# Ternary weights by scaling and rounding in place and a sign pass, instead of a sign pass and a compare-and-multiply

## The chip, the cores and the metric

The kernel runs on the 8 cores of one Trainium2 chip. Each core computes one batch row (512 tokens of width 512), and no core talks to another. The time is device microseconds of the slowest core.

## What is computed

One decoder block: self-attention (16 heads, 8 key heads), cross-attention to a context of 64 rows, and a feed-forward part with quantised weights. Only the last one is touched:

```python
def weight_quant(w):
    scale = jnp.clip(jnp.mean(jnp.abs(w)), EPS)
    q = jnp.clip(jnp.round(w / scale), -1.0, 1.0) * scale
...
xq = act_quant(fwht(x)); wq = weight_quant(w)
return jnp.einsum('bsh,oh->bso', xq, wq)
```

It is applied to `w_gate`, `w_up` (2048x512) and `w_down` (512x2048). The kernel keeps the ternary values -1, 0 and 1 as fp8 (`gate_w`, `up_w`, `down_w`) and applies the scale later (`wsc`).

## The kernel before

Each engine has its own hand-written program, and semaphores tie the five together. An engine runs its program strictly in order, so the place of a call in the lists at the end of each engine's block is its place in time.

The three ternary weights share one staging tile, `wst` (128 x 8192 fp32, 32 KB of each partition). It is worked in four quarters of 128x2048. For weight n (0 gate, 1 up, 2 down) and a quarter:

1. SyncE loads the quarter (`load_ffn`, L260). For n above 0 the load waits until the same quarter of the weight before is no longer needed (`ternary`, L266).
2. ScalarE writes the signs of the quarter to the fp8 tile (`signs`, L848 to L853) and then its absolute values over `wst`, with their row sum to `wabs` (`sums`, L855 to L859).
3. When all four sums are there, TensorE adds them over the partitions (`sum_weights`, L453), and VectorE makes the mean and half of it, `wthr` (`thresholds`, L1102).
4. VectorE makes `(|w| > wthr) * sign` (`ternary`, L1112 to L1116) and frees the quarter.

Where this lies in the run:

- Signs and sums of gate stand on ScalarE beside the 32 score blocks whose row maxima are taken (`SIGNS_BESIDE`, `SUMS_BESIDE`). VectorE makes the first two gate quarters just before the 32 exponentials and the other two between the additions of probabilities (L1382 to L1387).
- The exponentials (L876 to L884, tile `pt`, six buffers) need scores of TensorE (L495, two PSUM buffers, each free again when its exponential is read), and from the seventh on also the additions that POOL (`low_sum`) and VectorE (`high_sum`, L1160 to L1172) make of the earlier ones. TensorE weighs the values with them (L508) and adds `psum` for the denominators (L525).
- Up's signs and sums follow the last exponential on ScalarE; its ternary passes stand on VectorE between the steps of the cross-attention, the first after `latent_low(1)` (L1399 to L1411). `latent_low` (L1198) makes `qc_lo`, which `rope_queries` of TensorE waits for.
- Down's signs and sums are on ScalarE in the cross-attention. Its ternary passes are on VectorE: two ahead of the feed-forward loop and two in its first round (L1448, L1459).
- In that loop (token tiles t = 0 to 3) VectorE scales the gate (`scaled_gate`), ScalarE takes the Silu (`ffn_silu`), VectorE multiplies (`hidden`), and beside it the next tiles are rotated and rounded (`ffn_xt` and `ffn_intT` on ScalarE, `ffn_xt_low` and `ffn_scales` on VectorE).

Of the kernel before, what the change touches and what calls it, by code (L numbers as in the profile page):

```python
# [12 lines left out]
P = 128  # L13
# [13 lines left out]
HP = H // 2  # L27
# [26 lines left out]
SIGNS_BESIDE = [3, 11, 15, 22]  # L54
SUMS_BESIDE = [8, 12, 17, 25]
# [25 lines left out]
signs wabs wtot_ps wtot ternary  # L81
# [8 lines left out]
def block_kernel(nc, x, seg, ctxT, wq, wk, wv, wo, wkvc, wdq, wuqT, wqr, wuk, wkr2, wkrs2, wuv, wox,  # L90
                 gateT, upT, downT, had, rope_self, rope_cross, krope, iota, ident, out):
    ctx = ExitStack()
    with ctx:
# [59 lines left out]
        wthr = place("wthr", [P, 3], F32)  # L153
# [190 lines left out]
        def _(pe):  # L344
# [440 lines left out]
            sum_weights(1)  # L785
# [44 lines left out]
        def _(act):  # L830
# [17 lines left out]
            def signs(n, quarter):  # L848
# [4 lines left out]
                act.activation(w, wst[:, cols], ACT.Sign, saturate=False).then_inc(sems["signs"], 1)  # L853

            def sums(n, quarter):  # L855

                act.wait_ge(sems["signs"], 4 * n + quarter + 1)
                cols = slice(F * quarter, F * (quarter + 1))
                act.activation(wst[:, cols], wst[:, cols], ACT.Abs, accum_out=wabs[:, n, quarter:quarter + 1]  # L859
                               ).then_inc(sems["wabs"], 1)  # L860

            def signs_and_sums(n, quarter):
                signs(n, quarter)
                sums(n, quarter)
# [112 lines left out]
            for n in range(32):  # L977
# [18 lines left out]
                elif n in SIGNS_BESIDE:  # L996
                    signs(0, SIGNS_BESIDE.index(n))
# [6 lines left out]
            signs_and_sums(1, 0)  # L1004
            signs_and_sums(1, 1)
# [3 lines left out]
            signs_and_sums(1, 2)  # L1009
            for half in range(2):  # L1010
                for t in (2 * half, 2 * half + 1):
                    evacuate_xt(4 + t, 4 + t % 2, xT[:, :, t * P:(t + 1) * P])
                if half:
# [4 lines left out]
                    signs_and_sums(1, 3)  # L1018
# [3 lines left out]
            for p in range(HP):  # L1022
                act.copy(vp_hi[:, p, :], vp[:, p, :]).then_inc(sems["vp_hi"], 1)  # L1023
# [3 lines left out]
            signs_and_sums(2, 0)  # L1027
            cross_exp(0)
            signs_and_sums(2, 1)
            cross_exp(1)  # L1030
            signs_and_sums(2, 2)
# [3 lines left out]
            signs_and_sums(2, 3)  # L1035
# [8 lines left out]
            for t in range(NT + 3):  # L1044
                if t < NT:
                    ffn_silu(t, (0, 1))
                if t >= 3:
# [5 lines left out]
                if t < NT:  # L1053
                    ffn_silu(t, (2, 3))
                if t + 2 < NT:
# [7 lines left out]
        def _(dve):  # L1063
# [38 lines left out]
            def thresholds(n):  # L1102
# [6 lines left out]
                step(dve.tensor_scalar(wthr[:, n:n + 1], wsc[:, n:n + 1], 0.5, None, ALU.mult))  # L1109
                settle()  # L1110

            def ternary(n, quarter):  # L1112

                cols = slice(F * quarter, F * (quarter + 1))
                w = ternary_w[n][:, :, :].rearrange("p c n -> p (c n)")[:, cols]
                dve.scalar_tensor_tensor(w, wst[:, cols], wthr[:, n:n + 1], w, ALU.is_gt, ALU.mult, saturate=False  # L1116
                                         ).then_inc(sems["ternary"], 1)
# [163 lines left out]
            def hidden(t, g):  # L1281
# [4 lines left out]
                if t > 2 and g == 0:  # L1286
                    dve.wait_ge(sems["had2_ps"], FG * (t - 2))
                dve.tensor_tensor(hid[t % 3][:, 4 * g:4 * g + 4, :].rearrange("p u q -> p (u q)"), sgate[:, n % 2, :],  # L1288
# [122 lines left out]
            ternary(1, 3)  # L1411
# [16 lines left out]
            ternary(2, 0)  # L1428
# [5 lines left out]
            ternary(2, 1)  # L1434
# [3 lines left out]
            for t in range(NT + 3):  # L1438
# [7 lines left out]
                if t < NT:  # L1446
                    if t == 0:
                        ternary(2, 3)  # L1448
# [7 lines left out]
                if t < NT:  # L1456
                    hidden(t, 1)
                    if t == 0:
                        ternary(2, 2)  # L1459
# [217 lines left out]
```

## Time and profile before

| | us |
|---|---|
| median of 3 runs (lowest, highest) | 370.01 (369.51, 370.4) |
| span of the profiled execution, slowest core (core 5) | 369.6 |
| spans of the eight cores | 361.8 to 369.6 |
| TensorE busy | 328.1 (89%) |
| VectorE busy | 269.2 (73%) |
| ScalarE busy | 162.3 (44%) |
| POOL busy | 145.4 (39%) |
| chain that ended last, by engine | PE 47%, DVE 24%, DMA 12%, issue 8%, POOL 4%, ACT 2% |

The busy times are of core 5 over its whole span. PE is TensorE (PEld its weight loads), DVE is VectorE, ACT is ScalarE, POOL is GpSimd and SP is SyncE. A number such as L1116 is a line of the kernel; times are microseconds from the start of the span unless marked ns. The engine that sets the pace changes from stage to stage, so the totals have to be read stage by stage.

### The profile page before, as it was taken

Reading aid. Unit: us, or ns where it says so; the run is one execution under the profiler, and the core shown is the slowest. Engines: PE = TensorE matmul, PEld = TensorE weight load, DVE = VectorE, ACT = ScalarE, POOL = GpSimd, SP = SyncE. Lnnn points to the kernel's source line nnn. Section 1 sums busy time; section 2 is a strip of 40 time slices with the busy share of each in tenths; the row PEclk is TensorE's granted clock in tenths of the full one; section 3 lists DMA queues with packets and bytes.
Section 4 is the critical chain, followed back from the end, with each engine's and each line's share of the span. In section 5 each row is a group of like instructions: output and inputs, shape, how many; then the busy total and the mean of one; then the engine's idle time right before and its main releaser. Section 6 shows DMA issues by size and latency. Waiting matters only on the chain.

```text
span 369.6 us, 5058 instructions; the slowest of 8 cores (361.8 to 369.6 us)
## 1 busy us (share of the span) xinstructions
PE 328.1 (89%) x2014; PEld 233.1 (63%) x2014; DVE 269.2 (73%) x354; ACT 162.3 (44%) x198; POOL 145.4 (39%) x106
## 2 busy tenths in 40 slices
PE   6999609999999799999999999998999767778795
PEld 6888407895535233333477777887889757776472
DVE  3578005547788989964456797796979999999962
ACT  2611111237464646667645553653253423335442
POOL 2286120001001836730625691504103748859300
PEclk9888855556888778868999999999999998989989
DMA  6999999099940450304100074040000000000001
GB/s 185 295 299 192 179 260 350 29 115 204 321 146 0 166 180 0 113 3 110 31 2 0 15 214 116 0 115 0 0 3 2 2 1 2 2 0 30 0 30 57
DMA packets 17222, 34.82 MB, mean 94 GB/s; under 512 B 1872, under 2 KB 6480, under 8 KB 15920
## 3 DMA queue, kind: packets, MB, share of 16 engines
q1 hardware_dynamic: 16672, 33.46, 34.5%
q0 software_dynamic: 528, 1.05, 0.9%
q8 instruction: 16, 0.26, 0.3%
q14 instruction: 6, 0.05, 0.1%
HBM read 28.67 MB, written 1.05 MB: 80 GB/s over the span
## 4 chain that ended last, share of the span: by engine, by line
PE 47%; DVE 24%; DMA 12%; issue 8%; POOL 4%; ACT 2%; SPq 1%; ACTq 0%; DVEq 0%; POOLq 0%
PE ps L558 6%; PE ps L477 5%; DMA ks<-parts 5%; PE ps L560 4%; PE ps L559 4%; DMA wox_sb<-in_wox 4%; PE ps L435 3%; PE ps L591 2%; PE ps L550 2%; DVE sg L1277 2%; DVE gmax L1316 2%; PE ps L379 2%; PE ps L592 2%; PE ps L525 2%; PE ps L508 2%
## 5 line engine op out<-in xcount | busy, mean ns | idle before, releaser
L1142 DVE TENSOR_REDUCE negmax<-ps 128x2 f32<-128x1024 f32 x32 | 38.6, 1223 | 40.0 <-PE ps L477 39.6
L477 PE MATMUL ps<-ks,qs 96*128 96x512 f32 x64 | 30.6, 586 | 12.0 <-issue 12.0
L883 ACT ACTIVATE pt<-ps 128x1024 f32<-128x1024 f32 x32 | 31.6, 1023 | 22.1 <-PE ps L495 12.8
L477 PEld LDWEIGHTS ps<-ks,qs 96*128 96x128 f32 x64 | 14.6, 269 | 22.2 <-issue 15.4
L1564 POOL TENSOR_TENSOR psum<-pt,pt 128x1024 f32<-128x1024 f32 x4 | 12.2, 3044 | 40.3 <-ACT pt L883 27.5
L495 PEld LDWEIGHTS ps<-qs,ks 98*128 98x128 f32 x64 | 12.6, 228 | 21.4 <-ACT pt L883 18.7
L495 PE MATMUL ps<-qs,ks 98*128 98x512 f32 x64 | 23.8, 492 | 2.4 <-ACT pt L883 2.2
L669 PE MATMUL ps<-had_sb,hid 128*128 128x128 f32 x128 | 19.3, 312 | 7.4 <-DVE hid L1288 3.4
L669 PEld LDWEIGHTS ps<-had_sb,hid 128*128 128x128 f32 x128 | 17.8, 222 | 8.7 <-DVE hid L1288 3.7
L859 ACT ACTIVATE wst<-wst 128x2048 f32<-128x2048 f32 x12 | 23.0, 1914 | 0.3
L654 PE MATMUL ps<-fqT,gate_w 128*128 128x128 bf16 x256 | 17.8, 225 | 4.5 <-DVE sg L1277 4.4
L508 PE MATMUL ps<-pt,vw 128*32 128x512 f32 x128 | 21.3, 744 | 0.0
L929 ACT ACTIVATE sgate<-sg 128x512 f32<-128x512 f32 x16 | 10.0, 632 | 24.5 <-DVE sg L1277 24.5
L1572 POOL TENSOR_TENSOR vp_lo<-vp,vp_hi 128x512 fp32r<-128x512 f32 x8 | 17.1, 2167 | 7.7 <-ACT vp_hi L1023 7.7
L654 PEld LDWEIGHTS ps<-fqT,gate_w 128*128 128x128 fp8e4 x256 | 15.7, 101 | 5.9 <-issue 5.8
L1586 POOL TENSOR_TENSOR ex<-ex,xrec 128x1024 f32<-128x1024 f32 x4 | 9.5, 2393 | 22.2 <-DVE xrec L1234 22.2
L654 PE MATMUL ps<-fqT,up_w 128*128 128x128 bf16 x256 | 17.8, 225 | 0.0
L1181 DVE RECIPROCAL rcp<-ps 128x512 f32<-128x512 f32 x4 | 13.4, 3350 | 5.1 <-PE ps L525 5.1
L1543 POOL DMA_DIRECT2D had_sb<-in_had x1 | 1.0, 1003 | 40.2 <-DMA qs<-parts 40.2
L1604 POOL TENSOR_TENSOR hid_b<-hid 128x512 f32<-128x512 f32 x8 | 14.3, 1786 | 6.2 <-DVE hid L1288 5.9
L534 PE MATMUL ps<-wo_sb,aT 128*128 128x512 f32 x32 | 16.0, 664 | 0.0
L654 PEld LDWEIGHTS ps<-fqT,up_w 128*128 128x128 fp8e4 x256 | 15.8, 101 | 0.0
(191 smaller groups left out, 860.3 us busy)
## 6 DMA issues: line engine op xcount, KB each, us to landing
wst<-in_gateT SPq DMA_DIRECT2D x4, 1024.0 KB, 21.8
wox_sb<-in_wox SPq DMA_DIRECT2D x8, 512.0 KB, 12.6
wst<-in_upT SPq DMA_DIRECT2D x4, 1024.0 KB, 5.7
wst<-in_downT SPq DMA_DIRECT2D x4, 1024.0 KB, 6.6
qs<-parts SPq DMA_DIRECT2D x12, 256.0 KB, 12.9
wuqT_sb<-in_wuqT SPq DMA_DIRECT2D x1, 1536.0 KB, 13.7
ks<-parts SPq DMA_DIRECT2D x6, 256.0 KB, 13.5
xcur<-in_x SPq DMA_DIRECT2D x4, 256.0 KB, 5.0
```

Source lines behind the costliest of these rows:

```text
L477: mm = pe.matmul(ps[:, b0 + u, :], qs[0:96, h + u, t * P:(t + 1) * P], ks[0:96, h // 2, :], start=True, stop=True)
L495: mm = pe.matmul(ps[:, b0 + u, :], ks[0:98, pair, kt * P:(kt + 1) * P], qs[0:98, 2 * pair + u, :], start=True, stop=True)
L508: mm = pe.matmul(ps[HD * strip:HD * (strip + 1), b, :], vw[:, kt, g * HD:(g + 1) * HD], pt[(8 * c + 2 * kt + strip // 2) % 6][:, 512 * (st ...
L534: mm = pe.matmul(ps[:, t + 2, :], aT[:, c, t * P:(t + 1) * P], wo_sb[:, c, :], start=c == 0, stop=c == KC - 1)
L558: pe.matmul(to, a, b, start=start, stop=False)
L559: pe.matmul(to, a, b_lo, start=False, stop=False)
L654: mm = pe.matmul(ps[:, b, u * P:(u + 1) * P], w[:, c, f:f + P], fqT[:, t % 2, c, :], start=c == 0, stop=c == KC - 1)
L669: mm = pe.matmul(ps[:, b, u * P:(u + 1) * P], hid[t % 3][:, 4 * g + u, :], had_sb[:, 0, 0:P].bitcast(F32), start=True, stop=True)
L859: act.activation(wst[:, cols], wst[:, cols], ACT.Abs, accum_out=wabs[:, n, quarter:quarter + 1]).then_inc(sems["wabs"], 1)
L883: act.activation(pt[j % 6][:, :], ps[:, b0:b0 + 2, :].rearrange("p b q -> p (b q)"), ACT.Exp, scale=SELF_SCALE).then_inc(sems["probs"], 1)
L1142: dve.tensor_reduce(negmax[:, t, h:h + 2], ps[:, b0:b0 + 2, :], AX.X, ALU.max, negate=True).then_inc(sems["smax"], 1)
L1572: pool.tensor_tensor(to, whole, hi.bitcast(F32), ALU.subtract).then_inc(sems[name + "_lo"], 1)
```

## The change

ScalarE's first pass over a quarter now only sums the absolute values: it reads `wst`, writes to the fp8 tile (where the values are overwritten later) and leaves `wst` as it was. VectorE then computes `w / scale + 12582912` in place in fp32, which rounds to an integer, and ScalarE's second pass takes the sign of that minus the constant (a bias of one value per partition) and writes the ternary weight. `wthr` gives way to a reciprocal, `winv`. So each quarter still has two passes on ScalarE and one on VectorE; the two-operand pass of VectorE becomes a one-operand one, and the second ScalarE pass comes after it. The calls are placed anew.

```diff
-SIGNS_BESIDE = [3, 11, 15, 22]
-SUMS_BESIDE = [8, 12, 17, 25]
+SUMS_BESIDE = [3, 11, 15, 22]
+SIGNS_AFTER = [4, 8, 12, 16]
+UP_SUMS_AFTER = [24, 28]
...
             for t in range(2):
                 project_out(t, (KC - 1,))
+            sum_weights(1)
             for t in range(2, NT):
                 project_out(t, range(KC))
...
             latent_queries(1)
-            sum_weights(1)
...
+            def sums(n, quarter):
                 act.wait_ge(sems[f"in_ffn{quarter}"], 16 * (n + 1))
...
+                act.activation(w, wst[:, cols], ACT.Abs, saturate=False, accum_out=wabs[:, n, quarter:quarter + 1]
+                               ).then_inc(sems["wabs"], 1)
+            def signs(n, quarter):
+                act.wait_ge(sems["scaled"], 4 * n + quarter + 1)
...
+                act.activation(w, wst[:, cols], ACT.Sign, bias=unmagic[:, :], saturate=False).then_inc(sems["ternary"], 1)
...
             for j in range(2 * H):
                 exponentials(j)
...
+                if j in SIGNS_AFTER:
+                    signs(0, SIGNS_AFTER.index(j))
+                elif j in UP_SUMS_AFTER:
+                    sums(1, UP_SUMS_AFTER.index(j))
-            signs_and_sums(1, 0)
-            signs_and_sums(1, 1)
+            sums(1, 2)
+            sums(1, 3)
...
-            signs_and_sums(1, 2)
...
-                    signs_and_sums(1, 3)
...
-            for p in range(HP):
-                act.copy(vp_hi[:, p, :], vp[:, p, :]).then_inc(sems["vp_hi"], 1)
+            for quarter in range(4):
+                signs(1, quarter)
+                for p in (2 * quarter, 2 * quarter + 1):
+                    act.copy(vp_hi[:, p, :], vp[:, p, :]).then_inc(sems["vp_hi"], 1)
...
-            signs_and_sums(2, 0)
+            sums(2, 0)
...
                     ffn_silu(t, (0, 1))
+                if t == 0:
+                    signs(2, 0)
+                    signs(2, 1)
...
                     ffn_silu(t, (2, 3))
+                if t == 0:
+                    signs(2, 2)
+                    signs(2, 3)
...
+            def scaled(n, quarter):
+                dve.wait_ge(sems["wabs"], 4 * n + 4)
                 cols = slice(F * quarter, F * (quarter + 1))
-                dve.scalar_tensor_tensor(w, wst[:, cols], wthr[:, n:n + 1], w, ALU.is_gt, ALU.mult, saturate=False
-                                         ).then_inc(sems["ternary"], 1)
+                dve.tensor_scalar(wst[:, cols], wst[:, cols], winv[:, n:n + 1], MAGIC, ALU.mult, ALU.add
+                                  ).then_inc(sems["scaled"], 1)
...
             thresholds(0)
-            ternary(0, 0)
-            ternary(0, 1)
+            for quarter in range(4):
+                scaled(0, quarter)
             for n in range(2 * KC - 1):
                 sum_probabilities(n)
-                if n in (0, 3):
-                    ternary(0, 2 + n // 3)
...
             ln_normalise(7, xcur[:, 3, :])
+            thresholds(1)
+            for quarter in range(4):
+                scaled(1, quarter)
             latent_low(0)
             rotate_queries(0)
             latent_low(1)
-            thresholds(1)
-            for quarter in range(2):
-                ternary(1, quarter)
             mask_and_centre(0)
-            ternary(1, 2)
...
-            ternary(1, 3)
```

`scaled(2, q)` takes the place of `ternary(2, q)` on VectorE: quarters 0 and 1 ahead of the feed-forward loop, 2 and 3 in its first round. POOL gets one memset more at the start.

## Rows read from the trace of the kernel before

**Rows 1.** Windows: length, busy time (instructions) of PE, PEld, DVE, ACT, POOL, clock, DMA, GB/s
```profile
115.00:170.00 55.00, 50.40 (x245) 17.29 (x244) 46.21 (x27) 36.29 (x37) 30.40 (x10) 0.77 0.23 78
170.00:192.40 22.40, 21.65 (x80) 11.73 (x78) 12.61 (x20) 11.53 (x13) 8.39 (x10) 0.91 0.25 59
192.40:275.00 82.60, 81.61 (x466) 65.03 (x466) 66.14 (x102) 38.78 (x49) 33.66 (x20) 1.00 0.18 52
275.00:350.00 75.00, 59.84 (x716) 52.87 (x714) 73.45 (x113) 30.12 (x43) 48.70 (x30) 0.95 0.01 5
```

**Rows 2.** Tile `wst`: passes on it, duration ns min/median/max, first and last start
```profile
L859 ACT ACTIVATE wst<-wst x12: 1910/1913/1922, 74.2 to 248.4; 128x2048 f32<-128x2048 f32 x12
...
L1116 DVE SCALAR_TENSOR_TENSOR gate_w<-wst,wthr,gate_w x4: 2340/3396/4467, 116.3 to 145.1; 128x2048 fp8e4<-128x2048 f32 x4
...
L1116 DVE SCALAR_TENSOR_TENSOR up_w<-wst,wthr,up_w x4: 2257/3231/3379, 206.8 to 237.0; 128x2048 fp8e4<-128x2048 f32 x4
...
L1116 DVE SCALAR_TENSOR_TENSOR down_w<-wst,wthr,down_w x4: 2337/2342/2352, 263.0 to 283.6; 128x2048 fp8e4<-128x2048 f32 x4
```

**Rows 3.** Three lines of VectorE with one tensor operand: duration ns min/median/max
```profile
L1083 DVE TENSOR_SCALAR xn<-xcur,mv,rstd x12: 514/542/547, 7.6 to 277.9; 128x512 f32<-128x512 f32 x12
...
L1264 DVE TENSOR_SCALAR gdiag<-ident_f,fs x4: 277/763/1266, 268.3 to 301.8; 128x128 f32<-128x128 f32 x4
...
L1339 DVE TENSOR_SCALAR f2q<-fv x2: 694/694/694, 350.3 to 359.4; 128x1024 bf16<-128x1024 f32 x2
```

**Rows 4.** ScalarE's timeline among the exponentials: start, us, instruction, idle before and releaser
```profile
120.23 1.94 ACT L883 ACTIVATE pt<-ps 128x1024 f32<-128x1024 f32 x2 [0.91 <-PE ps L495]
...
126.51 2.95 ACT L883 ACTIVATE pt<-ps 128x1024 f32<-128x1024 f32 x3 [2.27 <-DVE psum L1172]
...
138.33 3.94 ACT L883 ACTIVATE pt<-ps 128x1024 f32<-128x1024 f32 x4 [0.98 <-POOL psum L1564]
```

**Rows 5.** TensorE's timeline: in the exponentials, ahead of the rotary queries, in the feed-forward
```profile
127.58 0.81 PE L495 MATMUL ps<-qs,ks 98*128 98x512 f32 x2 [1.95 <-ACT pt L883]
...
145.27 1.26 PE L525 MATMUL ps<-psum,ones 128*32 128x512 f32 x8 [0.49 <-DVE psum L1163]
...
191.23 1.09 PE L362 MATMUL ps<-ident_f,xn 128*128 128x128 f32 x8
192.46 0.35 PE L558 MATMUL ps<-qc,wqr_hi 128*128 128x256 f32 x1
...
306.00 1.49 PE L654 MATMUL ps<-fqT,gate_w 128*128 128x128 bf16 x16 [2.14 <-DVE sg L1277]
...
310.31 1.06 PE L654 MATMUL ps<-fqT,up_w 128*128 128x128 bf16 x16
```

**Rows 6.** VectorE's timeline: start of the exponentials, around `latent_low(0)`, first feed-forward round
```profile
116.34 6.74 DVE L1116 SCALAR_TENSOR_TENSOR gate_w<-wst,wthr,gate_w 128x2048 fp8e4<-128x2048 f32 x2
123.00 3.39 DVE L1172 TENSOR_TENSOR psum<-pt,pt 128x1024 f32<-128x1024 f32 x1
...
188.65 0.55 DVE L1083 TENSOR_SCALAR xn<-xcur,mv,rstd 128x512 f32<-128x512 f32 x1 [0.75 <-POOL rstd L1498]
...
191.74 0.42 DVE L1202 TENSOR_TENSOR qc_lo<-ps,qc 64x256 fp32r<-64x256 f32 x1 [0.59 <-ACT qc L1021]
...
278.95 2.34 DVE L1116 SCALAR_TENSOR_TENSOR down_w<-wst,wthr,down_w 128x2048 fp8e4<-128x2048 f32 x1
...
281.81 0.68 DVE L1268 TENSOR_TENSOR xT_lo<-ps,xT 128x512 fp32r<-128x512 f32 x1
```

**Rows 7.** POOL's timeline at the start of the exponentials
```profile
118.50 2.42 POOL L1564 TENSOR_TENSOR psum<-pt,pt 128x1024 f32<-128x1024 f32 x1 [27.47 <-ACT pt L883]
```

**Rows 8.** ScalarE's timeline in the first feed-forward round
```profile
275.39 1.28 ACT L929 ACT_TABLE_LOAD   x1
...
279.07 0.63 ACT L929 ACTIVATE sgate<-sg 128x512 f32<-128x512 f32 x1 [0.92 <-DVE sg L1277]
...
280.23 0.60 ACT L838 CAST xT<-ps 128x512 fp32r<-128x512 f32 x1
```

More of the change, by code:

```diff
@@ L80 @@
 kv_ps kv kr_ps kr kd kT_ps kT vT_ps vT ak_ps ak vo_ps vo
-signs wabs wtot_ps wtot ternary
+magic wabs wtot_ps wtot scaled ternary
 smax_ps smax nms nmt_ps nmt st_ps probs low_sum high_sum pv den at wo_ps x1
@@ L152, in block_kernel @@
         wsc = place("wsc", [P, 3], F32)
-        wthr = place("wthr", [P, 3], F32)
+        winv = place("winv", [P, 3], F32)
+        unmagic = place("unmagic", [P, 1], F32)
         kvT = place("kvT", [P, LK], F32)
@@ L852, in signs @@
                 w = ternary_w[n][:, :, :].rearrange("p c n -> p (c n)")[:, cols]
-                act.activation(w, wst[:, cols], ACT.Sign, saturate=False).then_inc(sems["signs"], 1)
-            def sums(n, quarter):
-                act.wait_ge(sems["signs"], 4 * n + quarter + 1)
-                cols = slice(F * quarter, F * (quarter + 1))
[L859 to L864, printed above, removed]
+                act.activation(w, wst[:, cols], ACT.Abs, saturate=False, accum_out=wabs[:, n, quarter:quarter + 1]
+                               ).then_inc(sems["wabs"], 1)
+            def signs(n, quarter):
+                act.wait_ge(sems["scaled"], 4 * n + quarter + 1)
+                if n == 0 and quarter == 0:
+                    act.wait_ge(sems["magic"], 1)
+                act.wait_ge(sems["wabs"], 4 * n + quarter + 1)
+                cols = slice(F * quarter, F * (quarter + 1))
+                w = ternary_w[n][:, :, :].rearrange("p c n -> p (c n)")[:, cols]
+                act.activation(w, wst[:, cols], ACT.Sign, bias=unmagic[:, :], saturate=False).then_inc(sems["ternary"], 1)
             def values(t):
@@ L995, in _ @@
                     maxima(0)
-                elif n in SIGNS_BESIDE:
-                    signs(0, SIGNS_BESIDE.index(n))
                 elif n in SUMS_BESIDE:
@@ L1021, in _ @@
                     act.copy(qc[m][:, 256 * half:256 * half + 256], ps[0:(P, QC1)[m], 6 + m, 0:256]).then_inc(sems["qc"], 1)
-            for p in range(HP):
-                act.copy(vp_hi[:, p, :], vp[:, p, :]).then_inc(sems["vp_hi"], 1)
+            for quarter in range(4):
+                signs(1, quarter)
+                for p in (2 * quarter, 2 * quarter + 1):
+                    act.copy(vp_hi[:, p, :], vp[:, p, :]).then_inc(sems["vp_hi"], 1)
             act.wait_ge(sems["den"], KC)
-            signs_and_sums(2, 0)
+            sums(2, 0)
             cross_exp(0)
-            signs_and_sums(2, 1)
+            sums(2, 1)
             cross_exp(1)
-            signs_and_sums(2, 2)
+            sums(2, 2)
             cross_evacuate(0)
@@ L1034, in _ @@
             cross_exp(2)
-            signs_and_sums(2, 3)
+            sums(2, 3)
             cross_exp(3)
@@ L1108, in thresholds @@
                 settle()
[L1109 removed]
+                step(dve.reciprocal(winv[:, n:n + 1], wsc[:, n:n + 1]))
                 settle()
[L1112 removed]
+            def scaled(n, quarter):
+                dve.wait_ge(sems["wabs"], 4 * n + 4)
                 cols = slice(F * quarter, F * (quarter + 1))
[L1115 to L1117 removed]
+                dve.tensor_scalar(wst[:, cols], wst[:, cols], winv[:, n:n + 1], MAGIC, ALU.mult, ALU.add
+                                  ).then_inc(sems["scaled"], 1)
             def rotate(j):
@@ L1287, in hidden @@
                     dve.wait_ge(sems["had2_ps"], FG * (t - 2))
+                elif t == 2 and g == 0:
+                    dve.wait_ge(sems["ternary"], 12)
                 dve.tensor_tensor(hid[t % 3][:, 4 * g:4 * g + 4, :].rearrange("p u q -> p (u q)"), sgate[:, n % 2, :],
@@ L1427, in _ @@
             thresholds(2)
-            ternary(2, 0)
+            scaled(2, 0)
             residual2(2)
@@ L1433, in _ @@
             ffn_ln(2)
-            ternary(2, 1)
+            scaled(2, 1)
             ffn_scales(1)
@@ L1447, in _ @@
                     if t == 0:
-                        ternary(2, 3)
+                        scaled(2, 2)
                     hidden(t, 0)
@@ L1458, in _ @@
                     if t == 0:
-                        ternary(2, 2)
+                        scaled(2, 3)
                     scaled_gate(t, 3)
```

2 lines of the change are left out of this document (1 added, 1 removed).

## The prediction

> **What bounds the kernel now.** I read the windows by stage first, because the kernel changes its pace-setter four times, then the timelines of the engines where the change puts or takes work. Four stages matter [rows 1]. In the exponentials (115 to 170 us) TensorE is busy 50.4 of 55.0 us, but ScalarE has only 55.0 - 36.3 = 18.7 us to spare and TensorE and ScalarE work hand in hand: each waits for the other's last piece. From 170 to 192.4 TensorE is busy 21.65 of 22.4. From 192.4 to 275 it is busy 81.61 of 82.6 us at a granted clock of 1.00: nothing that VectorE saves there can shorten it, and whatever holds TensorE up for a microsecond lengthens it by one. From 275 to 350 VectorE is busy 73.45 of 75.0 us and sets the pace, while ScalarE has much room on average (30.12 busy) but stands in a chain with VectorE. Of the twelve ternary passes of VectorE [rows 2], those of gate lie in the first stage, those of up and two of down in the TensorE-bound one, and only two of down in the VectorE-bound one.
>
> **The new VectorE pass.** Its form isn't in the trace at this size. The nearest are one-operand passes from SBUF: 1024 elements took 0.694 us and 512 with two pointer operands 0.542 [rows 3]. Twice the first is 1.39 us for 2048 elements, and on the line through both (0.152 us for 512 more) it is 1.00; I take 1.3 us as nearer to the first, whose size is half of the new pass and which pays its fixed part once. The two-operand pass of today takes 2.34 when alone [rows 2]; this is my upper bound for the new one too, should it not get the speed of one operand. So a pass saves 1.04 us. Twelve save 12.5 us of VectorE's time, but only two of them where VectorE is bound. A cost stays: beside a busy POOL a gate pass takes up to 4.47 instead of 2.34, 2.1 more, near the length of the POOL instruction that runs (2.42) [rows 2, 7]; and a short one-operand instruction takes 1.27 instead of 0.28 [rows 3]. So a shorter pass can still wait for a whole POOL instruction.
>
> By the Trainium skill (VectorE: DVE Perf Modes, "The perf-mode tier table") a one-operand fp32 pass of 2048 from SBUF takes 1227 ns, and its GPSIMD page (GPSIMD Engine Reference, "Specifications") says that this form contends with GpSimd for SBUF; with 1.23 in place of 1.3 the sum below would be 0.4 us smaller. Its page ScalarE: Activation LUTs ("What ACT_TABLE_LOAD costs") adds about 93 ns for a pointer operand, so that a sign pass would take 2.0 us; no row here has this pass with a pointer.
>
> **ScalarE.** The number of its passes is unchanged: 12 sums at 1.91 and 12 signs at about the same [rows 2]; they move. Ahead of 115 us half of gate's passes go; ScalarE isn't what ends there, so I cost that at nothing (below nothing by at most 0.3 us). In the exponentials four sign passes (7.6 us) and two sums of up come in. In the cross-attention, four sign passes of down go (7.6 us, TensorE-bound, worth nothing), and signs of up come before the `vp_hi` copies; POOL's `vp_lo` then starts 2 us later but isn't asked for until 20 us after it ends. In the first feed-forward round four sign passes come in.
>
> **Exponentials: +3.5 us (0 to +6).** (a) VectorE has four passes in a row where it had two: from 116.34, 4 x 1.2 = 4.8, so 121.2 if POOL leaves it alone; but POOL starts at 118.50 [rows 6, 7] and the third and fourth pass each wait for a POOL instruction (1.2 + 2.1), so 123 to 125.8 where it was 123.0. The addition L1172 behind them, which released the exponential at 126.51 [rows 4, 6], comes 0 to 2.7 us later or up to 1.6 earlier. (b) A sign pass after exponentials 4, 8, 12 and 16 delays the next exponential by 1.9. After 4, that is hidden by the wait until 126.51 [rows 4], in which TensorE stood 1.95 [rows 5]. A pair of exponentials takes ScalarE 1.94 [rows 4] and one of the sixteen pairs takes TensorE 50.4 / 16 = 3.15 [rows 1], so ScalarE has 1.2 in hand for each pair, and an exposed sign pass costs from 1.9 - 1.2 = 0.7 to the whole 1.9. I take 0.7 after 8; 1.4 after 12, where the next exponentials of the old order came without a pause from 138.33 on [rows 4] and nothing is in hand; and 1.2 after 16. That is 3.3. (c) The two gate passes among the additions are gone: the last ran from 145.1 to 147.4 [rows 2], while the denominators that VectorE's next addition waited for were done at 146.5 [rows 5], so -0.8. (d) The two sums of up come where ScalarE has 1.2 in hand for each pair; between 0 and 0.9 each, together 1.0. 3.3 - 0.8 + 1.0 = 3.5. The upper end adds the 2.7 of (a), the lower end has all four sign passes in ScalarE's 18.7 spare microseconds.
>
> **Latent queries: +3.4 us (0 to +8), and +1.5 for the clock (0 to +2.5).** This is the new wait. The four `scaled(1, q)` now stand on VectorE ahead of `latent_low(0)`. VectorE ends `ln_normalise(7)` at 188.65 + 0.55 = 189.2 [rows 6], the scale takes 0.6, and 4 passes at 1.25 (they overlap a little) end at 194.8. `qc_lo`, which was ready at 191.74 + 0.42 = 192.16 [rows 6], comes at 194.8 + 0.8 = 195.6. TensorE ended its transposes at 192.32 and began the rotary queries at 192.46 [rows 5], so it had nothing in hand and now stands 3.4 us, with all that is queued behind it: `rope_queries(0)`, `latent_queries(1)`, the cross-attention. As the stage behind is TensorE-bound to 275, all of it stays in the time. At 2.34 a pass it would be 4 x 1.05 = 4.2 more. After a gap of 2.14 us in the feed-forward, 16 matmuls took 1.49 us where 16 of the same shape took 1.06 once the clock was back, and this lasted from 306.0 to 310.3, in which three such groups, at 0.9 apiece, would have needed 2.7: 1.6 lost [rows 5]. A gap of 3.4 us at the full clock (1.00, the 2.4 GHz level) should bring the same, 1.5.
>
> **Cross-attention: 0.** VectorE is free of four passes of up, 12 us of busy time [rows 2], but TensorE's 81.6 busy microseconds stay [rows 1]. What would cost is a bound that moves past TensorE; none is near, as POOL and ScalarE are busy for under half.
>
> **Feed-forward: +1.9 us (-2.1 to +4).** VectorE's two passes there give back 2 x 1.04 = 2.1. But `signs(2, 0)` and `signs(2, 1)` stand on ScalarE between the Silu at 279.07 and the copy to `xT3` at 280.23 [rows 8]: 3.9 us. That copy then ends at 284.7 rather than 280.8, and VectorE, which reaches `ffn_xt_low(2)` (281.81 before [rows 6]) at 280.7, waits for it 4.0 us with the gate scaling, the hidden products and `ffn_scales(2)` queued behind. 4.0 - 2.1 = 1.9. The other two signs delay the rounding of tile 2 to 293.6, in time for what VectorE then does. VectorE is bound, so 1.9 stays to the end; `ffn_down` needs the weights only 40 us later.
>
> **The sum.** 369.6 + 3.5 + 3.4 + 1.5 + 0 + 1.9 = 379.9 for the profiled span. The median lies 0.4 above it, so 380.3.
>
> **Rivals.** (1) Faster: the relief of VectorE wins. If the passes at 116 end before POOL's additions pile up, the addition L1172, which took 3.39 beside POOL [rows 6], ends up to 4 us earlier, the sign passes fit in ScalarE's spare time, and the feed-forward keeps its -2.1: 369.6 - 4.0 + 3.4 - 2.1 = 366.9, 367.3 as a median. It decides once exponentials and feed-forward give more than the 3.4 of the latent queries. For it speaks the 18.7 us; against it, that two more contended passes stand there. (2) The sign passes cost nothing and VectorE's gain in the feed-forward is just eaten: 369.6 + 3.4 = 373.0, 373.4 as a median. (3) The change doesn't do what it says: the one-operand pass runs at the two-operand speed, 2.34. Then 4.2 more in the latent queries, 2.1 more in the feed-forward and 2 more in the exponentials: 388.6. The 0.694 for 1024 speaks against. (4) Sign isn't at hand beside Silu on ScalarE. The trace shows one table load before the first Silu, 1.28 us [rows 8], and copies served behind it without another, but no sign; switching there and back twice would be four loads, 5.1 us, all in the chain of the first round: 385.4.
> The Trainium skill (ScalarE: Activation LUTs, "What ACT_TABLE_LOAD costs") gives 2.66 us for a whole switch, which would make rival (4) 10.6 us, and its section "Table sets: the hidden batching unit" says that cheap functions are in every set, which makes it unlikely.
>
> **How the numbers follow.** Forecast (all three stages lose, 376 to 386): 0.64. Rival (1) 0.12, (2) 0.12, (3) 0.05, (4) 0.07. The range 371.5 to 387.0 leaves out (1) and (3), 0.17. Low is rival (2) with 2 us of gain in the exponentials; high is the forecast with the upper ends of the exponentials (2.5) and of the feed-forward (2.1) and 2 more in the latent queries. A difference of 0.2% (0.7 us) is about what a measurement of this kernel can tell. Faster has rival (1), 0.12, and 0.02 of the tails; same 0.04; slower 0.82.
>
> **What would show it.** In the profile after: `wst<-wst` on VectorE at 1.2 to 1.4 us alone and up to 3.5 beside POOL; TensorE idle for some 3.4 us ahead of L558 at about 196 (plus the shift), released by VectorE's `qc_lo`; in the feed-forward VectorE idle 4 us ahead of `xT_lo`, released by ScalarE; ScalarE's spare time in the exponentials down from 18.7 us by some 8. Wrong would be the whole if TensorE doesn't wait at `qc_lo`, if the window 115 to 170 isn't longer, or if more than two table loads appear.

## The result, and the profile after

The changed kernel takes 388.06 us (median of 4 runs, 387.21 to 391.31) against 370.2 for the kernel before in the same session: 1.0485 times as long, 95% interval 1.0432 to 1.0537. The prediction was 380.3 with a range of 371.5 to 387.0. The sign is right, the time lies above the range. The profiled execution took 387.21; its longest span is core 0 with 385.5, where core 5 of before had 369.6.

The page of after shows every engine with less busy time than the kernel before had on its slowest core, and yet a longer run:

```profile
PE 325.8 (85%) x2014; PEld 233.0 (60%) x2014; DVE 252.3 (65%) x354; ACT 161.1 (42%) x198; POOL 136.7 (35%) x107
```

VectorE did give back 269.2 - 252.3 = 16.9 us of busy time, and the run is longer all the same. To see where the time went I cut every core's run at the same five points of the work: the first exponential, the first matmul of the output projection, the first rotary-query matmul, the first gate matmul and the last write of the result. These are medians of the eight cores, in us:

| | first exponential at | exponentials | output projection, latent queries | cross-attention | feed-forward |
|---|---|---|---|---|---|
| before | 114 | 52.9 | 22.9 | 82.6 | 89.5 |
| after | 113 | 58.0 | 24.3 | 89.8 | 91.3 |
| difference | -1 | +5.1 | +1.4 | +7.2 | +1.8 |
| predicted | 0 | +3.5 | +3.4 | +1.5 (clock) | +1.9 |

The last four differences make 15.5 us. The surprise is the cross-attention, where the change gives TensorE no work. The passes themselves are as long as I took them to be. Tile `wst` in core 0 of after (durations ns min/median/max), which answers to [rows 2]:

```profile
L1126 DVE TENSOR_SCALAR wst<-wst,winv x12: 1278/1280/3406, 116.2 to 300.5; 128x2048 f32<-128x2048 f32 x12
...
L866 ACT ACTIVATE up_w<-wst,unmagic x4: 2002/2004/2004, 219.9 to 228.7; 128x2048 fp8e4<-128x2048 f32 x4
```

1.28 us where the old pass took 2.34, but still up to 3.41 beside POOL. By the Trainium skill (VectorE: DVE Perf Modes, "The perf-mode tier table") such a pass takes 1227 ns; the trace has 1280. The sign pass with its bias read through a pointer takes 2.00, 0.09 more than the sign pass of before without one (1.91, L853 of before). By the Trainium skill (ScalarE: Activation LUTs, "What ACT_TABLE_LOAD costs") a pointer operand adds about 93 ns; the trace agrees.

The windows of core 0 by stage, which answer to [rows 1] (same columns):

```profile
115.00:170.00 55.00, 41.90 (x200) 14.49 (x200) 41.23 (x26) 40.65 (x40) 29.64 (x10) 0.88 0.22 78
170.00:192.40 22.40, 21.57 (x95) 9.95 (x96) 11.78 (x18) 8.78 (x10) 8.24 (x10) 1.00 0.20 59
192.40:275.00 82.60, 78.56 (x428) 62.38 (x427) 47.10 (x79) 32.48 (x41) 25.01 (x19) 0.90 0.18 51
275.00:350.00 75.00, 61.88 (x698) 56.37 (x698) 66.31 (x112) 33.06 (x45) 37.67 (x27) 0.96 0.01 1
```

In the third window the granted clock is 0.90, where [rows 1] has 1.00. VectorE's timeline at the latent queries and in the first feed-forward round (start, us, instruction, idle before) answers to [rows 6]:

```profile
116.21 9.12 DVE L1126 TENSOR_SCALAR wst<-wst,winv 128x2048 f32<-128x2048 f32 x4
125.25 3.37 DVE L1182 TENSOR_TENSOR psum<-pt,pt 128x1024 f32<-128x1024 f32 x1
...
192.57 0.55 DVE L1093 TENSOR_SCALAR xn<-xcur,mv,rstd 128x512 f32<-128x512 f32 x1 [0.75 <-POOL rstd L1507]
193.61 4.87 DVE L1126 TENSOR_SCALAR wst<-wst,winv 128x2048 f32<-128x2048 f32 x4
198.40 0.74 DVE L1212 TENSOR_TENSOR qc_lo<-ps,qc 128x256 fp32r<-128x256 f32 x2
...
298.71 0.69 DVE L1278 TENSOR_TENSOR xT_lo<-ps,xT 128x512 fp32r<-128x512 f32 x1 [3.81 <-ACT xT L840]
```

All three predicted waits are there: `qc_lo` comes behind four scaling passes, VectorE stands 3.81 us at `xT_lo` for ScalarE, and the first addition L1182 starts at 125.25, within the 123 to 125.8 of the prediction. TensorE's timeline in core 0 of after shows what hangs on `qc_lo`, and answers to [rows 5]:

```profile
195.15 1.09 PE L364 MATMUL ps<-ident_f,xn 128*128 128x128 f32 x8
199.35 0.36 PE L560 MATMUL ps<-qc,wqr_hi 128*128 128x256 f32 x1 [3.10 <-issue]
...
205.31 0.58 PE L560 MATMUL ps<-qc,wqr_hi 64*128 64x256 f32 x1
205.70 0.41 PE L561 MATMUL ps<-qc_lo,wqr_hi 64*128 64x256 f32 x1
205.91 0.41 PE L562 MATMUL ps<-qc,wqr_lo 64*128 64x256 f32 x1
...
213.75 5.88 PE L552 MATMUL ps<-xT,wdq_sb 128*128 128x128 f32 x32
```

The same place in core 5 of before:

```profile
194.61 0.38 PE L558 MATMUL ps<-qc,wqr_hi 128*128 128x256 f32 x1
...
195.16 0.38 PE L558 MATMUL ps<-qc,wqr_hi 64*128 64x256 f32 x1
...
201.17 4.28 PE L550 MATMUL ps<-xT,wdq_sb 128*128 128x128 f32 x32
```

Three matmuls of the rotary queries go by in 0.94 us in after (the next three start at 206.25, and 206.25 - 205.31 = 0.94) and in 0.55 in before (194.61 to 195.16). The whole of `rope_queries(0)` takes 213.75 - 199.35 = 14.4 us in place of 8.7, and `latent_queries(1)` behind it 5.88 in place of 4.28: 7.3 us together, which is the 7.2 of the table. The windows of core 0 around it show the granted clock:

```profile
192.00:196.20 4.20, 4.20 (x33) 3.52 (x32) 3.52 (x7) 1.09 (x3) 0.54 (x1) 1.00 0.01 4
196.20:199.40 3.20, 0.10 (x2) 0.08 (x1) 2.94 (x4) 2.60 (x4) 1.46 (x1) 1.00 0.00 0
199.40:206.00 6.60, 6.60 (x24) 5.12 (x24) 2.27 (x6) 0.00 (x0) 3.63 (x2) 0.55 0.00 0
206.00:214.00 8.00, 8.00 (x27) 5.98 (x27) 3.17 (x9) 0.00 (x0) 0.00 (x0) 0.50 0.00 0
214.00:217.00 3.00, 3.00 (x14) 2.78 (x15) 0.61 (x2) 0.00 (x0) 0.00 (x0) 0.50 0.00 0
217.00:224.00 7.00, 7.00 (x45) 5.32 (x43) 0.84 (x2) 4.71 (x6) 1.49 (x2) 0.99 0.08 23
```

TensorE is idle for 3.1 us, then busy without a pause from 199.4 to 217, and for nearly all of that stretch the clock is at 0.50, the 1.2 GHz level. The other cores show the same: behind the gap the clock stood at 0.50 for about 17 us in five cores, whose cross-attention took 89.7 to 89.8 us, and for about 20 us in three, which took 90.9 to 91.3.

Rivals (3) and (4) of the prediction are settled by this trace alone. The pass isn't at the two-operand speed; that rival (3) had 388.6 us, next to the measured 388.06, is chance, since its cause is absent. And ScalarE of core 0 has two table loads in the whole run, as before:

```profile
0.73 1.28 ACT L961 ACT_TABLE_LOAD   x1 [0.73 <-PEq L1680]
...
289.45 1.28 ACT L931 ACT_TABLE_LOAD   x1
```

Down's sign passes ran from 293.7 to 304.9 between the Silus, so Sign ran beside Silu without a switch. Left to test: that the stall causes the slow clock and the slow clock the 7.2 us; what the parts of the exponentials' loss are; and whether the feed-forward's loss is the two signs ahead of `xT`.

### The profile page after: what moved, and what is told of

Its sections match the earlier page's. It is cut to its first block, busy times and chain, and to the rows that moved or that the text cites. A ratio compares the mean times of both kernels' runs of the same rounds, so it can differ in the third digit from the quotient of the medians.

```text
span 385.5 us, 5074 instructions; the slowest of 8 cores (374.2 to 385.5 us)
## 1 busy us (share of the span) xinstructions
PE 325.8 (85%) x2014; PEld 233.0 (60%) x2014; DVE 252.3 (65%) x354; ACT 161.1 (42%) x198; POOL 136.7 (35%) x107
## 4 chain that ended last, share of the span: by engine, by line
PE 49%; DVE 23%; DMA 10%; issue 9%; ACT 5%; POOL 3%; SPq 0%; ACTq 0%; DVEq 0%; POOLq 0%
PE ps L560 7%; PE ps L479 5%; PE ps L562 5%; PE ps L561 5%; DMA wox_sb<-in_wox 4%; DMA ks<-parts 4%; PE ps L437 3%; DVE wst L1126 3%; PE ps L552 3%; DVE hid_b L1313 2%; PE ps L497 2%; PE ps L510 2%; DVE sg L1287 2%; PE ps L593 2%; DVE gmax L1329 2%
## 5 line engine op out<-in xcount | busy, mean ns | idle before, releaser
L497 PEld LDWEIGHTS ps<-qs,ks 98*128 98x128 f32 x64 | 11.5, 214 | 33.0 <-ACT pt L885 26.6
L510 PE MATMUL ps<-pt,vw 128*32 128x512 f32 x128 | 19.2, 676 | 0.0
L1126 DVE TENSOR_SCALAR wst<-wst,winv 128x2048 f32<-128x2048 f32 x12 | 19.1, 1634 | 0.1
L1582 POOL TENSOR_TENSOR vp_lo<-vp,vp_hi 128x512 fp32r<-128x512 f32 x8 | 11.0, 1404 | 20.3 <-ACT vp_hi L1027 20.3
L560 PE MATMUL ps<-qc,wqr_hi 128*128 128x256 f32 (+1 forms) x32 | 15.0, 470 | 3.1 <-issue 3.1
L1204 DVE TENSOR_TENSOR xc<-ps,ropex_sb 128x256 f32<-128x256 f32 x16 | 6.8, 425 | 16.1 <-PE ps L562 16.1
L1596 POOL TENSOR_TENSOR ex<-ex,xrec 128x1024 f32<-128x1024 f32 x4 | 7.6, 1903 | 27.4 <-DVE xrec L1244 27.4
L1614 POOL TENSOR_TENSOR hid_b<-hid 128x512 f32<-128x512 f32 x8 | 13.2, 1653 | 9.1 <-DVE hid L1301 8.7
```

Source lines behind the costliest of these rows:

```text
L497: mm = pe.matmul(ps[:, b0 + u, :], ks[0:98, pair, kt * P:(kt + 1) * P], qs[0:98, 2 * pair + u, :], start=True, stop=True)
L510: mm = pe.matmul(ps[HD * strip:HD * (strip + 1), b, :], vw[:, kt, g * HD:(g + 1) * HD], pt[(8 * c + 2 * kt + strip // 2) % 6][:, 512 * (st ...
L560: pe.matmul(to, a, b, start=start, stop=False)
L1126: dve.tensor_scalar(wst[:, cols], wst[:, cols], winv[:, n:n + 1], MAGIC, ALU.mult, ALU.add).then_inc(sems["scaled"], 1)
```

## The experiments

The kernel before was timed again beside each group of experiments (medians of 367.4, 370.11 and 368.85 us), so times are compared by their ratio to it. The stages are of one profiled execution each. The exponentials vary most from one execution to the next: with the same code in that stage, their medians were 58.0, 58.6, 58.5, 60.2 and 58.6 us (after and experiments 1, 2, 4 and 5), so a difference of about 1 us there means little.

### 1. The scaling passes of up behind `latent_low(1)`

```diff
             thresholds(1)
-            for quarter in range(4):
-                scaled(1, quarter)
             latent_low(0)
...
             latent_low(1)
+            for quarter in range(4):
+                scaled(1, quarter)
```

> The changed kernel with one move: the four scaling passes of up stand behind latent_low(1) instead of ahead of latent_low(0). Theory: in the changed kernel TensorE stands 3.0 us ahead of the rotary queries and then runs until the cross scores at the lower clock, so that the stretch from the first rotary query to the first gate matmul is 89.8 us instead of 82.6; both come from the passes ahead of latent_low(0). So the stall goes to under 1 us and the stretch back to about 82.6: 388.1 - 3.0 - 7.2 = 378 us. Rival (the lower clock has another cause, such as what ScalarE and POOL now do there): only the 3.0 us go, 385. Rival (the passes are wanted early, since the loads of down hang on them): under 2 us.

377.76 us, 1.0283 of before [1.0235, 1.0332]; against after's 1.0485 that is 2.0% or 7.5 us less. Output projection and latent queries 20.9 (after 24.3), cross-attention 82.6 on all eight cores (89.8). The window of core 0 from the first rotary query on:

```profile
195.00:204.00 9.00, 8.87 (x50) 6.67 (x48) 5.32 (x15) 2.76 (x4) 4.72 (x2) 1.00 0.00 0
```

Without the stall the clock stays at 1.00 and the 7.2 us are gone. The two stages give 10.6 us; some 3 of them didn't arrive in the kernel's time (378 expected beside 370.2 is 1.021, and 1.0283 came). Exponentials (58.6) and feed-forward (92.1) of this run are 0.6 and 0.8 longer in the medians; where the rest went was not shown. The 0.8 is no effect of the move: in every run a core's feed-forward takes one of two lengths some 1.6 us apart (91.3 or 92.9 in after), and the median depends on how many cores take which.

### 2. The stall kept, but filled with work for TensorE

```diff
             pe.wait_ge(sems["in_wqr"], 32)
+            warm_up(14, 1)
             rope_queries(0)
```

> The changed kernel with 14 small matmuls on TensorE (128 columns, about 3 us) ahead of the first rotary query, where it waits for qc_lo anyway. It tells the wait from what the clock does after it. Theory: the wait stays at about 3 us, but the clock doesn't fall, and the stretch behind is 82.6 instead of 89.8 us: 388.1 - 7.2 = 381 us. Rival (the slow stretch isn't from the idle TensorE): no change, 388. Rival (the added matmuls last longer than the wait): up to 2 us of the gain lost, 383.

382.36 us, 1.0307 [1.0191, 1.0422]; the interval is wide, so the stages have to decide. `qc_lo` is as late as in after and the latent stage as long (24.4), but the cross-attention takes 82.6 on all eight cores. Core 0:

```profile
195.00:199.00 4.00, 4.00 (x34) 3.54 (x33) 3.58 (x7) 1.15 (x3) 0.28 (x1) 1.00 0.00 0
199.00:202.00 3.00, 3.00 (x29) 2.97 (x28) 2.88 (x4) 2.54 (x4) 1.32 (x1) 1.00 0.00 0
202.00:209.00 7.00, 7.00 (x41) 5.32 (x39) 4.12 (x11) 0.00 (x0) 3.78 (x2) 1.00 0.00 0
209.00:217.00 8.00, 8.00 (x51) 6.07 (x50) 2.77 (x8) 2.30 (x3) 0.00 (x0) 1.00 0.01 2
```

This parts the two costs: matmuls of no use in the gap (`warm_up`) leave the wait where it was and take away only the slow clock. So the clock is 7.2 us and the wait by itself about 3 (the latent stage has 24.4 here and 20.9 in experiment 1), and the failed term of the prediction is the clock's.

### 3. Gate's sign passes cut short in the exponentials

Only 128 of 2048 columns of each gate sign are done, so most of gate's weights are not ternary here; this leaves out ScalarE's time.

```diff
+                m = 128 if n == 0 else F
+                act.activation(w[:, 0:m], wst[:, cols][:, 0:m], ACT.Sign, bias=unmagic[:, :], saturate=False
+                               ).then_inc(sems["ternary"], 1)
```

> The changed kernel, where the four sign passes of gate among the exponentials write 128 of 2048 columns each (the rest of the gate weights isn't made), so that each takes some 0.4 us instead of 2.0. The stage of the exponentials grew from 54.9 to 60.8 us. Theory (ScalarE's sign passes hold up the exponentials): 3.3 of the 5.9 us go, 384.5. Rival (the four scaling passes of VectorE beside POOL hold them up, the addition they release came at 128.7 instead of 126.4): under 1 us goes, 387.5. Rival (both overlap, each hides behind the other): 1 to 2.5 us, 386.

384.23 us, 1.045 [1.0387, 1.0513]; exponentials 56.2, 1.8 less than after's 58.0, where the theory had 3.3. It is the second rival that came: the sign passes and the scaling passes overlap, and neither holds this stage alone. The timeline of ScalarE in after shows why:

```profile
120.53 2.00 ACT L866 ACTIVATE gate_w<-wst,unmagic 128x2048 fp8e4<-128x2048 f32 x1
...
128.74 1.94 ACT L885 ACTIVATE pt<-ps 128x1024 f32<-128x1024 f32 x2 [3.93 <-DVE psum L1182]
```

Here ScalarE stands 3.93 us for VectorE's first addition, which itself waited behind 9.12 us of scaling passes; where before had 2.27 [rows 4]. The sign passes lie partly in the shadow of that.

### 4. Down's sign passes spread over the feed-forward's start

```diff
             ffn_xt(0)
+            signs(2, 0)
             ffn_xt(1)
...
             ffn_intT(0)
+            signs(2, 1)
...
                     ffn_silu(t, (0, 1))
-                if t == 0:
-                    signs(2, 0)
-                    signs(2, 1)
```

The other two follow `ffn_xt(2)` and `ffn_round(2)`.

> The changed kernel, where the four sign passes of down stand where ScalarE is idle (behind ffn_xt(0), behind ffn_intT(0), behind ffn_xt(2), behind ffn_round(2)) instead of two and two behind the Silus of the first round. Theory (the two passes ahead of ffn_xt(2) hold VectorE 3.8 us, and the 2.1 us that the shorter passes give back are hidden by that): the feed-forward part gets 3.5 to 4 us shorter, 384.3. Rival (VectorE's order behind makes up for the wait): under 1 us, 387.5.

383.3 us, 1.0424 [1.0372, 1.0476], 0.6% less than after; feed-forward 87.5, 3.8 less than after and 2.0 less than before. In core 0 the `xT_lo` that waited 3.81 us now follows with no wait:

```profile
289.02 0.68 DVE L1301 TENSOR_TENSOR hid<-sgate,ps 128x512 f32<-128x512 f32 x1
289.74 0.69 DVE L1278 TENSOR_TENSOR xT_lo<-ps,xT 128x512 fp32r<-128x512 f32 x1
```

The wait of the prediction's term is thus measured, 3.8 (predicted 4.0). The 2.0 left over against before is what two shorter passes on the engine that sets the pace should give (predicted 2.1); no run changes their length alone.

### 5. Both moves together

The edits of 1 and 4.

> The low parts first (as in e1_low_first) and down's sign passes spread (as in e4_down_signs_spread) together. Stages from the first exponential to the end were 52.9, 22.9, 82.6 and 89.5 us before (median of the cores) and should now be 58, 21, 82.6 and 87.5. Theory (the stages are independent, the exponentials alone are left as a loss): 58 + 21 + 82.6 + 87.5 = 249.1 against 247.9 before, so 1 us or so slower than before in the sum of the stages, ratio about 1.005 to 1.01. Rival (the stages share something, a stall comes back elsewhere): 3 us or more above.

373.67 us (10 runs), 1.0073 [1.0032, 1.0113]. Stages 58.6, 21.5, 82.6, 88.4. In the stages the two gains add up, and what is left over before is the exponentials. In the kernel's time they gave more together (4.1%) than the two runs apart (2.0% and 0.6%); part of that is experiment 4's longer exponentials (60.2), the rest was not traced.

### 6. and 7. Two parts of the exponentials, from experiment 5

Experiment 6 puts `scaled(0, 2)` and `scaled(0, 3)` back among VectorE's additions, where the old passes stood:

```diff
-SIGNS_AFTER = [4, 8, 12, 16]
+SIGNS_AFTER = [4, 8, 12, 20]
...
-            for quarter in range(4):
-                scaled(0, quarter)
+            scaled(0, 0)
+            scaled(0, 1)
             for n in range(2 * KC - 1):
                 sum_probabilities(n)
+                if n in (0, 3):
+                    scaled(0, 2 + n // 3)
```

> As e5_both, with the third and fourth scaling pass of gate on VectorE back between the additions of probabilities (where the ternary passes stood before) and its fourth sign pass after exponential 20. In the changed kernel four passes in a row lasted from 116.2 to 125.3 us beside POOL, and the addition behind them came late. Theory (VectorE's queue beside POOL costs what the sign passes don't explain): the exponentials go from 58 to 56 us. Rival (the sign passes and sums on ScalarE are all of it): 58 stays, or longer, as each pass waits for POOL wherever it stands.

369.41 us, 0.9995 [0.9954, 1.0036]; exponentials 55.7, 2.9 less than in experiment 5. So two scaling passes cost 2.9 us more at the head of the stage than among the additions (the fourth sign pass moved too, from behind exponential 16 to behind 20).

Experiment 7 takes the two sums of up behind the last exponential:

```diff
-                elif j in UP_SUMS_AFTER:
-                    sums(1, UP_SUMS_AFTER.index(j))
+            sums(1, 0)
+            sums(1, 1)
```

> As e5_both, with up's first two sums behind the last exponential instead of after exponentials 24 and 28. I had costed them at 1.0 us together; in the changed kernel TensorE stood 1.3 and 1.8 us behind them. Theory: the exponentials get 2 to 3 us shorter (58 to 55.5), and the stage behind doesn't grow, as ScalarE waits there for the load of wqr. Rival (the waits are overlapped): 1 us. Rival (the sums are then late for the sum over the partitions that stands amid the output projection): what is gained comes back in that stage.

369.39 us, 1.0 [0.9957, 1.0043]; exponentials 56.0, so the two sums cost 2.6 us and not the 1.0 of the prediction, with no cost where they went (the latent stage takes 21.3). Each of the two brings the kernel to the time of before.

### 8. All of gate's weight work ahead of the exponentials

From experiment 7: the sums earlier, the mean at once, and scaling and signs beside the score blocks whose maxima are taken.

```diff
-SUMS_BESIDE = [3, 11, 15, 22]
+SUMS_BESIDE = [3, 5, 7, 9]
+SIGNS_BESIDE = [15, 17, 20, 23]
+SCALED_BESIDE = [14, 16, 18, 20]
...
-            sum_weights(0)
+                if n == 13:
+                    sum_weights(0)
...
+                elif n in SIGNS_BESIDE:
+                    signs(0, SIGNS_BESIDE.index(n))
...
-                if j in SIGNS_AFTER:
-                    signs(0, SIGNS_AFTER.index(j))
...
-            thresholds(0)
-            for quarter in range(4):
-                scaled(0, quarter)
+                if n == 13:
+                    thresholds(0)
+                if n in SCALED_BESIDE:
+                    scaled(0, SCALED_BESIDE.index(n))
```

> The one-operand scheme placed by what the runs say: as e7_up_sums_behind, and gate made wholly beside the row maxima (sums after score blocks 3, 5, 7, 9, the sum over the partitions after 13, scaling passes after 14 to 20, sign passes after 15 to 23), where POOL has nothing to do and VectorE and ScalarE wait for TensorE. Nothing of gate is left among the exponentials. Theory: the exponentials go to 52.9 us or a little under (before has four contended passes of VectorE there), the time ahead of them doesn't change, and the sum is 52 + 21 to 23 + 82.6 + 87.5 = 243 to 245, 3 to 5 us faster than before (ratio 0.99). Rival (the added passes delay the maxima and with them the start of the exponentials): the gain ahead is lost, ratio 1.0. Rival (the exponentials' loss has another cause): exponentials stay at 55 or more, ratio 1.0 to 1.01.

362.47 us (361.69 to 363.22), 0.9784 [0.9741, 0.9828]: faster than both kernels, by 1.7 to 2.6% than before. The exponentials take 45.7, much less than the theory's 52.9 or a little under, and their first starts at 113 as in after. VectorE's timeline in core 0 shows the passes between the maxima, each in a place where the maxima partly waited for TensorE anyway:

```profile
90.80 1.23 DVE L1155 TENSOR_REDUCE negmax<-ps 128x2 f32<-128x1024 f32 x1 [1.39 <-PE ps L481]
91.94 1.28 DVE L1129 TENSOR_SCALAR wst<-wst,winv 128x2048 f32<-128x2048 f32 x1
93.36 1.22 DVE L1155 TENSOR_REDUCE negmax<-ps 128x2 f32<-128x1024 f32 x1
94.81 1.23 DVE L1155 TENSOR_REDUCE negmax<-ps 128x2 f32<-128x1024 f32 x1 [0.23 <-PE ps L481]
95.95 1.28 DVE L1129 TENSOR_SCALAR wst<-wst,winv 128x2048 f32<-128x2048 f32 x1
```

All twelve passes now take 1270 to 1287 ns; none is held by POOL. The window of core 0 in the exponentials, clock 1.00:

```profile
115.00:165.00 50.00, 45.99 (x253) 16.34 (x254) 38.80 (x18) 37.71 (x41) 29.76 (x10) 1.00 0.36 112
```

### 9. and 10. The sign passes alone, and the scaling passes alone

45.7 is a base from which each part can be priced. Experiment 9 puts the four sign passes back after exponentials 4, 8, 12 and 16 in experiment 8:

```diff
-                elif n in SIGNS_BESIDE:
-                    signs(0, SIGNS_BESIDE.index(n))
...
+                if j in SIGNS_AFTER:
+                    signs(0, SIGNS_AFTER.index(j))
```

> As e8_gate_beside_maxima (45.7 us of exponentials), with gate's four sign passes of 2.0 us back after exponentials 4, 8, 12 and 16, and the scaling passes still ahead, beside the maxima. It gives the price of the sign passes alone. My prediction had 3.3 us for them. Theory (each costs 0.7 to the whole 1.9 us): 45.7 + 3.3 = 49.0 us. Rival (TensorE and ScalarE have nothing in hand, and stalls also lower the clock): 45.7 + 7.6 or more, 53 us or more. Rival (they hide in ScalarE's spare time): 46 us.

368.68 us, 1.0022 [0.9986, 1.0058]; exponentials 52.4: the sign passes alone cost 6.7 us, of the 8.0 that they last. The theory's 3.3 was far too low for them alone.

Experiment 10 is experiment 7 with gate's sign passes on 128 columns, as in 3, which leaves the four scaling passes at the head of the stage:

> As e7_up_sums_behind (56 us of exponentials), with gate's sign passes cut to 128 of 2048 columns (the rest of the gate weights isn't made). So only the four scaling passes of VectorE, in a row beside POOL, are left in the stage. It gives their price alone. Theory (they delay the first addition, which holds exponential 7 by 2 to 4 us, and the clock falls behind that stall): 45.7 + 5 = 51 us. Rival (they cost only the delay of one addition, 2 us): 48 us. Rival (all the loss is ScalarE's): 46 us.

366.98 us, 0.9964 [0.9923, 1.0004]; exponentials 53.2: the scaling passes cost 7.5 us (51.8 to 53.6 in seven cores, 50.2 in the eighth), with what the four cut sign passes of 0.39 us still add. Their rows in core 0:

```profile
112.82 9.14 DVE L1128 TENSOR_SCALAR wst<-wst,winv 128x2048 f32<-128x2048 f32 x4
121.88 3.35 DVE L1184 TENSOR_TENSOR psum<-pt,pt 128x1024 f32<-128x1024 f32 x1
```

Four passes that last 5.1 us elsewhere take 9.14 beside POOL, and the first addition follows them. Both prices may hold a part of the clock's too: in the window 115 to 165 of core 0 it is 0.93 in either experiment and 1.00 in experiment 8.

```profile
115.00:165.00 50.00, 42.86 (x238) 14.14 (x238) 32.58 (x17) 38.54 (x38) 28.89 (x10) 0.93 0.24 86
```

(core 0 of experiment 9). How much of the 6.7 and 7.5 is waiting and how much is the clock, no run separates. The cores of before speak for waiting: six had 0.77 to 0.81 in this window and took 52.8 to 54.1 us, two had 0.90 and 0.93 and took 52.9 and 53.0.

### 11. The old scheme at the early place

Is experiment 8's gain the new pass, or only the place? The kernel before, with its own passes moved to the same places:

```diff
-SIGNS_BESIDE = [3, 11, 15, 22]
-SUMS_BESIDE = [8, 12, 17, 25]
+BOTH_BESIDE = [3, 5, 7, 9]
+TERNARY_BESIDE = [14, 16, 18, 20]
...
-            ternary(0, 0)
-            ternary(0, 1)
...
+                if n in TERNARY_BESIDE:
+                    ternary(0, TERNARY_BESIDE.index(n))
```

> The kernel before with its own operations (signs first, two-operand compare-and-multiply), but gate made wholly beside the row maxima: signs and sums after score blocks 3, 5, 7, 9, the sum over the partitions after 13, the ternary passes after 14, 16, 18, 20. It tells the placing from the operation. Theory (what e8_gate_beside_maxima won in the exponentials is the placing): exponentials 45.7 instead of 52.9, feed-forward still 89.5 (87.5 was the shorter pass and the spread signs), latent queries 22; 7 us faster than before, ratio 0.981. Rival (the two-operand pass is too long beside the maxima, the start of the exponentials moves): half of it is lost, ratio 0.99.

370.1 us (10 runs), 1.0069 [1.0026, 1.0112]. The exponentials take 45.7 as in experiment 8, so the old passes had cost 52.9 - 45.7 = 7.2 us there. But they start at 118.5 in place of 114, which gives 4.7 of it back: the maxima, which VectorE makes, now wait for the weight passes. One pass in core 0, and five maxima in a row that no longer wait for TensorE:

```profile
87.55 2.34 DVE L1115 SCALAR_TENSOR_TENSOR gate_w<-wst,wthr,gate_w 128x2048 fp8e4<-128x2048 f32 x1
...
103.83 5.74 DVE L1141 TENSOR_REDUCE negmax<-ps 128x2 f32<-128x1024 f32 x5
```

By the stages some 2.5 us should be left, but the time of ten runs shows no gain (0.3 to 1.1% longer than before, where 0.981 was expected); where the rest went was not shown. Against experiment 8 the start is 5.5 us later (118.5 and 113.0). Four times 2.34 is 9.4 us of VectorE ahead of the exponentials, four times 1.28 is 5.1, a difference of 4.2. ScalarE's work beside the maxima differs as well, so that the 5.5 is VectorE's alone was not shown. Of what was tried, the placing alone (here) gains nothing, and the one-operand pass with gate's work among the exponentials (experiments 6 and 7) gains nothing either; only both together (experiment 8) do.

## Why the prediction was wrong

**The clock, +1.5 (0 to +2.5): this step failed.** It measured 7.2 us. I had scaled it from a feed-forward gap of 2.14 us, after which the slow stretch lasted 4.3 us [rows 5]. Here the gap was 3.1 us and the slow stretch 17.6 us (199.4 to 217, core 0). Experiments 1 and 2 show it twice over, once by taking the stall away, once by filling it. Had the term been 7.2, the sum would have been 386.0 with the rest unchanged, 2 us short of 388.06. The bound of 2.5 was the fault as much as the value: one row of a short gap says little of how long the clock stays down, and the range had no case for a longer stretch, although 192.4 to 275 is where TensorE sets the pace and every such microsecond counts.

**Latent queries, +3.4: the wait was right, the stage's growth not.** TensorE stood 3.10 us. The stage grew by only 1.4 in the medians, since it had itself been slow before: 22.7 to 23.2 us in the six cores of before whose clock was 0.91 or 0.92 in the window 170 to 192.4 [rows 1], but 21.3 and 21.9 in the other two, at 1.00. This is core 3:

```profile
170.00:192.40 22.40, 20.72 (x98) 12.96 (x96) 11.47 (x26) 13.37 (x17) 11.60 (x12) 1.00 0.09 23
```

The runs without the stall took 20.9 to 21.9. Against experiment 7 (21.3) the stall costs 24.3 - 21.3 = 3.0. The other 1.6 us were a gain of clock that the prediction didn't have; no run shows what brought it.

**Exponentials, +3.5 (0 to +6): in its range at +5.1; its terms were off by up to 1.6 us.** Term (d), 1.0 for the two sums of up, is 2.6 (experiment 7), the worst of them. Term (b), 3.3 for the sign passes, is 56.0 - 53.2 = 2.8 where they stand beside the scaling passes (experiments 7 and 10); alone they would cost 6.7 (experiment 9). Terms (a) and (c), together -0.8 for the passes of VectorE, are 53.2 - 52.9 = +0.3 (experiment 10 against before). The three make 5.7, against a median difference of 5.1. That (a) and (c) come near nothing hides two larger effects, neither of which the prediction had: standing four in a row at the head costs 2.9 us more than two and two (experiment 6), so that by subtraction the shorter pass gave some 2.6 back, an estimate. All four old passes cost 7.2 (experiment 11) and all four new ones about 7.5 (experiment 10). The common source: I costed a pass by what it added next to the wait that I saw in before, 1.95 us of TensorE [rows 5], and never asked what that wait itself was due to. By experiments 8 and 11 the stage is 7.2 us shorter without passes of this kind.

**Cross-attention, 0: right** as far as the passes go. Four passes fewer on VectorE changed nothing; 82.6 us stands in before and in every run but those with the unfilled stall.

**Feed-forward, +1.9: right** at +1.8, with its wait (3.8 for 4.0) and the remainder that the two shorter passes were to give (2.0 for 2.1, experiment 4).

**The new pass, 1.3 us (up to 2.34): right** at 1.28, and beside POOL 3.41 where "up to 3.5" was given. Rivals (1) and (2) fail at the exponentials, which got longer; (3) and (4) are settled above. Rival (1)'s idea does hold for another order of the calls: experiment 8 is what the relief of VectorE brings once no weight pass stands where POOL or ScalarE is needed.

The sum by measured parts is 369.6 + 5.1 + 1.4 + 7.2 + 1.8 = 385.1 for a span of 385.5; that it fits so closely is partly chance, as medians of cores are added to the span of one. The rest up to 388.06 is 2.6 of distance between span and median, where I had taken 0.4 over from before.

## What to carry to other kernels

Price an idle gap on TensorE in a TensorE-bound stretch as the gap and a slow clock behind it, and give the clock a wide range; here the second was more than twice the first. A cheaper pass on an engine pays only where that engine ends the wait, so after making it cheaper look for a stage with room for it (here beside the row maxima) before leaving it at its old place. And before costing an addition at "nothing, there is a wait", find what the wait is due to.

## What was not expected of the hardware

- After 3.1 us without a matmul the granted clock was 0.50 for some 17 us of uninterrupted matmuls (core 0 of after; 17 to 20 us in the eight cores), while after 2.14 us in the feed-forward of before it was back within 4.3 us [rows 5]. With the same wait filled by matmuls it stayed at 1.00. What decides between the two lengths was not tried.
- A one-operand VectorE pass of 1.28 us took up to 3.41 beside POOL additions (four in a row 9.12 us), where the four of up took 4.87 (both rows stand above). Shortening the pass didn't shorten the hold by POOL: the old pass lost up to 2.13 (4.47 - 2.34, [rows 2]), the new one 2.13 as well (3.41 - 1.28).
- Work in the exponentials costs more than the spare time suggests: with none of gate's weight work there the stage takes 45.7 us; with four VectorE passes in it, 5.1 us long alone and 9.14 beside POOL, 53.2.
